# Float32r and float32 products turned into three float16 products each, with scales from the data

### What is the reference?

```
z    = layernorm(x)                      # (2*2048, 256)
# attention, in segments of 128 tokens
h    = rmsnorm(z) * gamma
q,k,v = split(h @ w_qkv)                 # 256 x 3072
sim  = q @ concat(pm_k, k)^T * 64**-0.5  # causal, 128 x 144 per head
att  = (softmax(sim) @ concat(pm_v, v)) @ w_out
# experts
xn   = rmsnorm(z) * norm_w
q    = xn @ w_q^T                        # 8 heads x 2 x 128
sim1, sim2 = q . keys                    # 64 + 64 scores per head
fs, fi = top 8 of the 64 sums of (top 8 of sim1) and (top 8 of sim2)
hid  = gelu(xn . expert_down[fi]) * relu(fs)
out  = x + att + sum(hid * expert_up[fi])
```

### What does the change do?

Four groups of products (query/key/value, scores, down, up) take float16 high and low parts. Before the split, the operands are multiplied by powers of two taken from the largest magnitudes in the data; the evictions undo the scale. The up product was one float32 matmul a chunk and becomes three float16 ones. The token activations are split too: ScalarE copies the high part of each piece, VectorE subtracts for the low part. The largest magnitudes of the expert tables are found in the attention stage, a share a block. The up table is split by GpSimd and ScalarE at the start of the expert stage. There are four `left`/`right` buffers, so three of four units are built ahead of the pieces; `early` has two slots, not three. The first loads are in another order.

```diff
-    sp.dma_start(raw[:, k * 3 * INNER:(k + 1) * 3 * INNER], w_qkv[k * P:(k + 1) * P]) ...   # first
     sp.dma_start(raw[0:NK, KD * 3 * INNER:] ..., keys ...)
     sp.dma_start(v[:] ..., wq_rows[:, 0:8]) ; sp.dma_start(sc[:] ..., wq_rows[:, 8:16])
+    sp.dma_start(raw[:, k * 3 * INNER:(k + 1) * 3 * INNER], w_qkv[k * P:(k + 1) * P]) ...   # last
...
-            zhl = sb("zhl", [P, 2, KD, BLK], F32R)
+            zhl = sb("zhl", [P, 2, KD, BLK], F16)
...
+                def rows_max(i):
+                    dve.wait_ge(d_rows, 32 * i + 32)
+                    dve.tensor_reduce(out=am[:, bass.ds(2 * i, 2)], in_=share[:], axis=AX.X, op=ALU.max,
+                                      apply_absolute_value=True).then_inc(a_max, 1)
...
-            wd_h = sb("wd_h", [P, LO, KD, P], F32R)
+            wd_h = sb("wd_h", [P, LO, KD, P], F16)
+            tok_h = [sb(f"tok_h{w}", [P, LO, P], F16) for w in range(W)]
+            tok_l = [sb(f"tok_l{w}", [P, LO, P], F16) for w in range(W)]
...
+                pool.wait_ge(d_up, 16)
+                pool.wait_ge(x_scale, 4)
+                for m in range(ND2):
+                    chunk = rows[:, 2 * D * m:2 * D * (m + 1)]
+                    pool.tensor_scalar(out=chunk, in0=chunk, scalar1=up_s[:], scalar2=None,
+                                       op0=ALU.mult).then_inc(up_scaled, 1)
+                for m in range(ND2):
+                    pool.wait_ge(up_hi, m + 1)
+                    pool.tensor_tensor(out=upw_l ..., in0=rows ..., in1=upw_h ..., op=ALU.subtract).then_inc(up_lo, 1)
...
+                        if m == 0 and not first:
+                            act.wait_ge(tok_lo, NP * i)
+                    for n in range(NP):
+                        act.wait_ge(mul_done, NP * i + n + 1)
+                        if n % 8 == 0 and not first:
+                            act.wait_ge(up_done[n // 8], i)
+                        act.activation(tok_piece(tok_h, n), tok_piece(g, n), ACT.Copy).then_inc(tok_hi, 1)
...
-                    for half in range(2):
-                        gv = tok[:, :, half, q0:q0 + PC]
-                        last = dve.tensor_tensor(out=gv, in0=cps[n % 3][:, :, half].rearrange("p q c -> p c q"),
-                                                 in1=gv, op=ALU.mult)
-                    last.then_inc(mul_done, 1)
+                    gv = tok_piece(g, n)
+                    dve.scalar_tensor_tensor(out=gv, in0=cps[n % 3][:].rearrange("p e q c -> p c (e q)"), scalar=g_s[:],
+                                             in1=gv, op0=ALU.mult, op1=ALU.mult).then_inc(mul_done, 1)
+
+                def low(i, n, first):
+                    dve.wait_ge(tok_hi, NP * i + n + 1)
+                    if n % 8 == 0 and not first:
+                        dve.wait_ge(up_done[n // 8], i)
+                    dve.tensor_tensor(out=tok_piece(tok_l, n), in0=tok_piece(g, n), in1=tok_piece(tok_h, n),
+                                      op=ALU.subtract).then_inc(tok_lo, 1)
...
-                    for step in build(i, 0, first) + build(i, 1, first):
-                        step()
+                    early_units = 2 if first else 3
+                    for u in range(early_units):
+                        for step in build(i, u, first):
+                            step()
...
                     for n in range(NP):
                         times_c(i, n)
                         if n in steps:
                             steps[n]()
+                        if n > 0:
+                            low(i, n - 1, first)
                         if n == 9 and not first:
                             finish(i - 1, 1, isinstance(i, int) and i == 1)
+                    low(i, NP - 1, first)
                     finish(i, 0, first)
...
                 def up(i, w, c0, n, first):
                     if c0 == 0:
-                        pe.wait_ge(mul_done, NP * i + 8 * w + 8)
+                        pe.wait_ge(tok_lo, NP * i + 8 * w + 8)
...
-                        last = pe.matmul(ups[w][:, 0:D], slots(par)[:, w, c], upw[:, c],
-                                         start=(c == 0), stop=(c == LO - 1))
+                        last = split3(pe, ups[w][:, 0:D], tok_h[w][:, c], tok_l[w][:, c], upw_h[:, c], upw_l[:, c],
+                                      c == 0, c == LO - 1)
...
                     for n in range(8):
-                        up(i, par, 0, 4 * n, 4, first)
                         if n < 7:
                             c_piece(i, 9 + n, first)
+                        up(i, 0, 4 * n, 4, first)
```

### Where does the old version spend its time?

The page is one execution under the profiler, slowest core; times in us unless marked ns, Lnnn a source line. Parts: engine busy times, 40 slices in busy tenths (PEclk is TensorE's granted clock), DMA queues, the critical chain, the costliest instruction groups (busy, mean ns, idle before and its releaser), DMA issues.

```text
span 1937.7 us, 43165 instructions
## 1 busy us (share of the span) xinstructions
PE 1855.9 (96%) x15932; PEld 1655.1 (85%) x15932; DVE 1369.2 (71%) x4660; ACT 620.2 (32%) x1750; POOL 79.2 (4%) x207
## 2 busy tenths in 40 slices
PE   4999999999999999999489999999999999999999
PEld 4888888888888888888389998998989989899898
DVE  4388888888988888889866556564565655656554
ACT  2554454555544544555211111011111111111110
POOL 1000000000000000000000000000000000000000
PEclk9999999999999999999699999999999999999999
DMA  5000000000000000002200000000000000000000
GB/s 169 19 22 29 31 31 29 31 23 26 18 29 31 31 29 31 31 24 99 117 17 10 24 27 28 26 22 8 27 28 27 22 7 27 28 25 24 8 27 12
DMA packets 42720, 61.64 MB, mean 32 GB/s; under 512 B 5232, under 2 KB 38000, under 8 KB 42096
## 3 DMA queue, kind: packets, MB, share of 16 engines
q1 hardware_dynamic: 42608, 59.92, 9.3%
HBM read 39.78 MB, written 20.12 MB: 31 GB/s over the span
## 4 chain that ended last, share of the span: by engine, by line
PE 49%; issue 1%; DVE 1%; ACT 0%; DVEq 0%
PE ups L1322 24%; PE dps L256 6%; PE dps L258 6%; PE dps L257 6%; PE cps L1309 6%; PE cps L1297 0%; DVE early L1251 0%; PE ups L1297 0%; DVE right L1231 0%; DVE left L1214 0%; ACT early L1159 0%; DVE onehot L1222 0%; DVE res L1260 0%; DVEq L1259 0%
## 5 line engine op out<-in xcount | busy, mean ns | idle before, releaser
L1322 PE MATMUL ups<-upw,early 128*128 128x256 f32 x2048 | 504.9, 390 | 0.0
L1251 DVE TENSOR_TENSOR early<-cps,early 128x256 f32<-128x256 f32 x512 | 192.8, 419 | 364.4 <-PE cps L1309 191.6
L1322 PEld LDWEIGHTS ups<-upw,early 128*128 128x128 f32 x2048 | 371.1, 191 | 40.4
L1159 ACT ACTIVATE early<-dps 128x512 f32<-128x512 f32 x256 | 153.2, 598 | 766.5 <-PE dps L258 766.5
L256 PE MATMUL dps<-zb,wd_l 128*128 128x256 f32 x1024 | 289.5, 283 | 15.6 <-issue 15.6
L257 PE MATMUL dps<-zb,wd_h 128*128 128x256 f32 x1024 | 286.3, 280 | 0.0
L258 PE MATMUL dps<-zb,wd_h 128*128 128x256 f32 x1024 | 286.2, 280 | 0.0
L454 ACT ACTIVATE prob<-sim,negmax 128x144 f32<-128x144 f32 x512 | 188.5, 387 | 68.7 <-DVE negmax L690 68.7
L256 PEld LDWEIGHTS dps<-zb,wd_l 128*128 128x128 f32 x1024 | 193.1, 189 | 19.5 <-issue 19.3
L257 PEld LDWEIGHTS dps<-zb,wd_h 128*128 128x128 f32 x1024 | 193.1, 189 | 0.2
L258 PEld LDWEIGHTS dps<-zb,wd_h 128*128 128x128 f32 x1024 | 193.1, 189 | 0.0
(11 more groups left out here) (162 smaller groups left out, 3090.7 us busy)
## 6 DMA issues: line engine op xcount, KB each, us to landing
z_scratch<-zhl SPq DMA_DIRECT2D x16, 512.0 KB, 2.6
zb<-z_scratch SPq DMA_DIRECT2D x16, 512.0 KB, 3.6
xin<-in_L_attn_x SPq DMA_DIRECT2D x17, 256.0 KB, 2.6
xres<-in_L_attn_x SPq DMA_DIRECT2D x16, 256.0 KB, 2.6
out<-y SPq DMA_DIRECT2D x32, 128.0 KB, 1.7
early<-in_L_ffn_expert_down SPq DMA_DIRECT2D x1, 4096.0 KB, 12.6
upw<-in_L_ffn_expert_up SPq DMA_DIRECT2D x1, 4096.0 KB, 14.6
yb<-out SPq DMA_DIRECT2D x32, 128.0 KB, 2.1
```

The lines of the kernel that those rows point to most:

```text
L1159: act.activation(slots(par)[:, :, 2 * m:2 * m + 2].rearrange("p w c t -> p c w t"), dps[m % 2][:].rearrange("p c (w t) -> p c w t", w=W), ...
L1251: last = dve.tensor_tensor(out=gv, in0=cps[n % 3][:, :, half].rearrange("p q c -> p c q"), in1=gv, op=ALU.mult)
L1322: last = pe.matmul(ups[w][:, 0:D], slots(par)[:, w, c], upw[:, c], start=(c == 0), stop=(c == LO - 1))
```

### What were the times without the change?

| | us |
|---|---|
| median of 3 runs | 1937.69 (1937.23 to 1938.15) |
| the profiled execution | 1939.46, its span 1937.7 |
| TensorE busy | 1855.9 |
| VectorE busy | 1369.2 |
| ScalarE busy | 620.2 |
| GpSimd busy | 79.2 |
| up products, L1322, busy | 504.9 (2048 instructions) |
| `left`, L1214: one of 64 | 2.285 |
| `onehot`, L1222: one of 64 | 0.682 |
| `right`, L1231: one of 128 | 1.218 |
| multiply into `early`, L1251: one of 512 | 0.419 |
| preparation, L1189 to L1198, per block: 2 x 0.287, 0.220, 0.293, 4 x 0.351 | 2.5 |
| `res`, L1260: one of 32 | 0.481 |

### What was expected?

TensorE was taken to set the pace in both stages, with VectorE becoming its equal in the expert stage. 5.3 us times 16 blocks is 85 us; 1937.7 - 85 - 15 + 15 is about 1853; predicted 1855 us, range 1815 to 1900.

### Faster or slower?

Run time went down by 5.7%.

The kernel after takes 1826.47 us (median of 4 runs, 1825.86 to 1827.94), against 1937.92 us before in the same comparison: a ratio of 0.9426 (0.941 to 0.9443), 111 us less. The profiled execution has a span of 1824.1 us against 1937.7. First the page of the kernel after: busy time, share of the span and instructions of each engine; then the line of the queue that brings instructions.

The account below looks back on a forecast made before the run.

Parts of the forecast that it names:

- The main step: Expert stage, up product: four plain float32 products at 1.81 us become twelve float16 at 1.28 us, 8.5 us a block.
- Float16 takes only about 0.01 us from a float32r product: Products of 256 columns: 192 down products give 1.8 us an expert block, attention products about 1.3 us a block.
- An expert block was 58.8 us.: Expert stage: TensorE's work in a block, 58.8 us before, with nothing between its instructions, would fall to about 48.5 us.
- VectorE becomes the equal of TensorE: Expert block: VectorE needs 48 us; first-half up product waits 4 to 5 us for the eighth low part; block 53.5 us.
- The attention stage gives back 15 us: Attention stage: about 15 us gained in all; table maxima cost VectorE 1.2 us a block, held by its slack.
- Scale chains and GpSimd splitting the up table cost 15 us once.: Before the first up product: scale chains and GpSimd's split of the up table add about 15 us once.

### Why was the prediction right, and where its steps missed?

The main cause of the 111 us is the up product: four plain float32 products of 256 columns occupied TensorE for 1.81 us and twelve float16 ones occupy it for 1.31 us, in 16 groups a block, in a stage where TensorE set the pace. With the up product alone put back into float32 the kernel took 1919.45 us against 1826.47, which is 88 to 94 us of the gain, depending on whether ratios, medians or spans are compared. The time forecast, 1855 us, was 29 us too long; the range of 1815 to 1900 us held it. The main step was right, and three others missed. Step by step:

- "The up product's groups go from 1.81 to 1.28 us, 8.5 us a block." Measured 1.31 us and, from piece to piece, 2.28 to 1.78 us: 7.9 us a block. Right in mechanism, and 0.6 us a block too large.
- "Float16 takes only about 0.01 us from a float32r product; the down products give 1.8 us a block." The spacing went from 0.12 to 0.109 us. With the up product alone back in float32 a block took 57.29 us, where the undisturbed blocks of the kernel before took 58.8: 1.5 us, or 0.008 us a product. Near enough right; no run put the down products back alone.
- "An expert block was 58.8 us." This failed. It was read from 16 groups and the down products of one block, and only every second block was that long; the others took 61.7 to 63.0 us, and all together 60.33 on average. That nothing stands between TensorE's instructions is true inside a block and not at the turn of the loop. The loops went over two blocks a turn, and at each turn TensorE stood while its instructions were brought again. The change shortened the loop body to one block, which neither the description of the change nor the forecast mentions. With two blocks a turn put back, the kernel took 1842.19 us, 12 to 17 us more, and the instruction queue brought 100 pieces in place of 23.
- "VectorE becomes the equal of TensorE, and the up product waits 4 to 5 us a block for the eighth low part." The mechanism was right and its size was not: the wait was 1.66 us a block, and VectorE was busy for 44.5 of 51.2 us, TensorE for 49.5. The kernel after, waits from 1100 to 1750 us (in total, times, longest):

```profile
PE ups L297 <- DVE tok_l L1493: 21.6, 13, 1.7
```

The estimate added durations, 0.75 and 0.68 us for the multiply and the subtraction. But VectorE starts the next pass before the last has ended by the profile, as its timeline shows: 0.66 us after the multiply, 0.60 after the subtraction, so 1.26 us a piece in place of 1.45. With the one-hot unit built meanwhile that is about 1.9 us a piece in the first eight, against 1.78 for TensorE, where the forecast had 2.1 against 1.7.

```profile
1231.97 0.68 DVE L1493 TENSOR_TENSOR tok_l<-early,tok_h 128x512 f16<-128x512 f32 x1
1232.57 0.74 DVE L1485 SCALAR_TENSOR_TENSOR early<-cps,g_s,early 128x512 f32<-128x512 f32 x1
1233.23 0.68 DVE L1493 TENSOR_TENSOR tok_l<-early,tok_h 128x512 f16<-128x512 f32 x1
```

- "The attention stage gives back 15 us, since VectorE's slack holds the table maxima." This failed. An attention block became 0.55 us longer (54.79 to 55.34), and 14 of them took away what the reordered start had won (7.7 us). VectorE's idle tenth is no slack: the new reduction stands in a chain of row maxima, exponentials and transposes in which TensorE waits. With the reduction taken over a 64th of its columns, the block took 54.26 us and the kernel 1810.68 us. The other half of the step failed too: TensorE's work did get lighter, by about 1.5 us a block of busy time, but with the reduction nearly gone only 0.53 us of it came back as time.
- "Scale chains and GpSimd splitting the up table cost 15 us once." The change of stages became 17.2 us longer net of its lighter products, some 23 us without them: GpSimd splits the up table in 49 us, VectorE waits 16.7 us for it, and TensorE comes back at the lower clock. The place of the cost was as named and its size was half as large again. The start, up to the second attention block, became 7.7 us shorter. There the kernel before has TensorE wait 18.2 us for the `w_q` rows, which came behind the large weights, and the kernel after loads them ahead of those. Together that is 15 us, which is the forecast's number by luck. No run isolates either part; they rest on the traces. The wait at the start of the kernel before, from 0 to 95 us (in total, times, longest):

```profile
PE aux L818 <- DMA sc<-in_L_ffn_w_q: 18.2, 1, 18.2
```

In the forecast's terms the expert stage without its one-time costs gave 136 us (118.5 in 13 steady blocks, 12.3 behind them, an estimated 5.5 in the first block) where 85 were counted, the attention stage cost 8 us where a gain of 15 was counted, and the one-time costs were 15 as counted. The first two errors have opposite signs and leave the 29 us, so that the range held the time is in part luck. A steady expert block was forecast 5.3 us shorter and became 9.1 us shorter: 6.1 from the up product net of its wait, 1.5 from the down products, 1.5 from the loop.

### What carries over to other kernels?

Price a change of number type from start-to-start spacing at the same number of columns. Here float32r to float16 was worth about 0.01 us a product, and plain float32 to three float16 products 0.125 us a chunk (0.452 to 0.327). Read the period of a loop from an event that comes once a turn and over several turns: the stop at the turn isn't in any window inside a block. An engine that is idle a tenth of the time can still be in the chain that sets the block, so new work for it should be put where no other engine waits for what comes next, or on the engine that is idle. GpSimd had 367 of 400 us free here, but the maxima were not tried on it. An engine that stands still can also come back slower: look at the granted clock behind each stop.

### What did the runs show of the hardware?

- Loop turns of about 2300 and 2560 TensorE instructions made the block at the turn 2.0 to 4.2 us longer, with 11 pieces of 16.4 KB brought by the instruction queue each; turns of 1280 cost nothing: every period was 51.22 us.
- A standstill of 2.04 us at a turn of 2560 instructions was followed by 3.4 us at a granted clock of 0.50, and one of 1.87 us was not. The first made the block 3.9 us longer, the second 2.05.
- GpSimd's multiply of 128x512 float32 by a value per partition took 1.56 to 1.68 us in twelve of sixteen; its subtraction of two 128x512 tensors into float16 took 1.15 us each time. The pass with one tensor was the dearer, with VectorE at work (958 to 974 us) and with VectorE standing still (986.7 to 989.8 us).
- The four multiplies that ran while VectorE built its first two one-hot units (973.9 to 985.4 us) took 2.70 to 3.90 us. Ten others ran beside VectorE's split of the down table and its preparation and took 1.56 to 1.68 us. So it went by what VectorE did and not by whether it was busy; why wasn't tried.
